# Empty rows by one indirect transfer, spare tiles on a fixed empty tile, the tile table in four steps, and four weight copies on ScalarE

### What does this kernel compute?

```python
x = layernorm(x + attention(x))       # 16 heads of 8 channels, causal, low-rank terms added to both linear layers
x = layernorm(x + experts(x))         # each token goes to 2 of 8 experts
# experts: probs = softmax(x @ router_w); the two largest, divided by their sum, are the token's two gates
# an expert: (silu(x @ gate_proj[e]) * (x @ up_proj[e])) @ down_proj[e], with 352 hidden channels
```

### What was edited?

Five parts, all for the last phase:

1. **Empty rows by GpSimd.** `fills()` now works out one address for each of the 128 partitions (16 partitions for an expert, 8 rows each, so 128 empty rows an expert and not 256). GpSimd issues one indirect transfer that writes 1040 numbers from each partition (`scatter_fills`), between row scatters 2 and 3 of the last sequence. The source `fills_in` lies in memory that attention used, so GpSimd sets it once attention has ended: two memsets ahead of `inverse_deviation(B - 1)`. A mask `own_expert` is made at the start. SyncE's 8 register loads and 8 transfers go, and tiles 13 to 16 no longer stand among them.
2. **Spare tiles** point at the last 128 rows of the last region (`EMPTY_TILE`), written once by SyncE during attention.
3. **Order on GpSimd.** The result scatters 4 and 5 move from ahead of the last sequence's row scatters to behind them, and the waits on `ys_ready` between these are one lower.
4. **The table of the last phase** is worked out in steps 8 to 11 and not in steps 9 to 14.
5. **Weight copies** of tiles 10 to 13 are made by ScalarE (in steps 8 to 11), the others still by VectorE.

```diff
@@ names
+    FILL = E
+    EMPTY_TILE = REGION // P - 1
+        fills_in = take(FILL * ROW).rearrange("p (n c) -> p n c", n=FILL)
+        ACT_WEIGHTS = range(10, 14)
@@ sync
+                if g == 6 + E:
+                    sp.wait_ge(lists_ready, 1)
+                    sp.dma_start(rows_scratch[E * REGION - P:E * REGION, :], fill[:, 0, :]).then_inc(empty_filled, 16)
...
-            for j in range(TILES_FROM[1], TILES_FROM[2] - E // 2):
+            for j in range(TILES_FROM[1], TILES_FROM[2]):
                 load_rows(j)
-            sp.wait_ge(fills_ready, 1)
-            for e in range(E):
-                if e % 2 == 0:
-                    load_rows(TILES_FROM[2] - E // 2 + e // 2)
-                at = sp.value_load(fill_row[0:1, e:e + 1], min_val=e * REGION, max_val=e * REGION + TOKENS)
-                sp.dma_start(rows_scratch[bass.ds(at, 2 * P), :].rearrange("(p a) c -> p (a c)", a=2),
-                             fill[:, :, :].rearrange("p a c -> p (a c)")).then_inc(filled, 16)
             sp.wait_ge(tables_ready[2], 1)
             sp.wait_ge(scattered[B - 1], 2 * TB * 16)
-            sp.wait_ge(filled, 16 * E)
+            sp.wait_ge(filled, 16)
+            sp.wait_ge(empty_filled, 16)
@@ gpsimd
+            pool.memset(own_expert[:, :], 1.0).then_inc(fills_set, 1)
+            pool.wait_ge(fills_set, 1)
+            pool.affine_select(out=own_expert[:, :], in_=own_expert[:, :], compare_op=ALU.is_ge, fill=0.0,
+                               base=0, pattern=[[-(P // E), E]], channel_multiplier=1).then_inc(fills_set, 1)
+            pool.wait_ge(fills_set, 2)
+            pool.affine_select(out=own_expert[:, :], in_=own_expert[:, :], compare_op=ALU.is_ge, fill=0.0,
+                               base=P // E - 1, pattern=[[P // E, E]], channel_multiplier=-1)
...
+            pool.wait_ge(pv_done, G)
+            pool.memset(fills_in[:, :, :], 0.0).then_inc(fills_set, 1)
+            pool.wait_ge(fills_set, 3)
+            pool.memset(fills_in[:, :, C:C + 1].bitcast(I32), NO_ROW).then_inc(fills_set, 1)
+
+            def scatter_fills():
+                pool.wait_ge(fills_ready, 1)
+                pool.wait_ge(fills_set, 4)
+                numbers_of = rows_scratch.rearrange("r (c a) -> (r c) a", a=1)
+                pool.indirect_dma_start(numbers_of, bass.IndirectOffsetOnAxis(fill_row[:, 0:1].bitcast(U32), 0),
+                                        fills_in[:, :, :].rearrange("p n c -> p (n c)"), None).then_inc(filled, 16)
+
             inverse_deviation(B - 1)
             scatter_results(0)
             number_rows(B - 1)
             for j in range(1, FIRST_RESULTS - 2):
                 scatter_results(j)
             gates(B - 1)
-            for j in range(FIRST_RESULTS - 2, FIRST_RESULTS):
-                scatter_results(j)
             scatter_rows(B - 1, 0)
             scatter_rows(B - 1, 1)
-            at = FIRST_RESULTS + 1
-            for n, rows_ in ((0, (2,)), (1, (3, 4)), (2, (5,)), (3, (6, 7))):
+            at = FIRST_RESULTS
+            for n, rows_, result in ((0, (2,), 0), (1, (3, 4), 0), (2, (5,), 0), (3, (6, 7), 2)):
                 pool.wait_ge(ys_ready, at + n)
+                if n == 1:
+                    scatter_fills()
                 for r in rows_:
                     scatter_rows(B - 1, r)
+                for r in range(result):
+                    scatter_results(FIRST_RESULTS - result + r)
@@ scalar
+            def copy_weights(j):
+                e = act.value_load(expert_of[0:1, bass.ds(j, 1)], min_val=0, max_val=E - 1)
+                act.wait_ge(gu_full, j - DEEP + 1)
+                act.activation(GU_now[:, j % DEEP], GUW[:, bass.ds(e, 1), :, :].rearrange("p e w f -> p (e w) f"), ACT.Copy).then_inc(act_weights, 1)
...
+                for j in rows_in_step(s):
+                    if j in ACT_WEIGHTS:
+                        copy_weights(j)
                 if s < ET:
                     silu(s)
@@ vector
-                    link(dve.tensor_scalar(behind_p, first_p, -1.0, finish[:, LISTS - 1:LISTS], ALU.mult, ALU.add))
+                    link(dve.tensor_scalar(behind_p, first_p, -1.0, float(EMPTY_TILE), ALU.mult, ALU.add))
...
             def fills():
                 link(dve.tensor_tensor(fill_f[:, :], counts[:, PHASES - 1], region_f[:, :], ALU.add))
-                dve.tensor_copy(fill_row[:, :], fill_f[:, :]).then_inc(fills_ready, 1)
+                link(dve.tensor_tensor(fill_f[:, :], fill_f[:, :], own_expert[:, :], ALU.mult))
+                link(dve.tensor_reduce(fill_at[:, :], fill_f[:, :], AX_X, ALU.add))
+                dve.tensor_scalar(fill_row[:, :], fill_at[:, :], float(ROW), None, ALU.mult).then_inc(fills_ready, 1)
...
                 if s == 8:
                     fills()
+                    list_lengths(PHASES - 1)
                 if s == 9:
-                    list_lengths(PHASES - 1)
+                    list_ends(PHASES - 1)
+                    lists_passed(PHASES - 1)
                 if s == 10:
-                    list_ends(PHASES - 1)
+                    tiles_lists(PHASES - 1)
+                    tiles_firsts(PHASES - 1)
                 if s == 11:
-                    lists_passed(PHASES - 1)
...
                     tiles_rows(PHASES - 1)
```

More of the change, by code:

```diff
@@ L237, in causal_attention_then_top2_experts @@
         fill_f = sb("fill_f", [P, E])
-        fill_row = sb("fill_row", [P, E], I32)
+        fill_at = sb("fill_at", [P, 1])
+        fill_row = sb("fill_row", [P, 1], I32)
+        own_expert = sb("own_expert", [P, E])
         region_f = sb("region_f", [P, E])
@@ L324, in causal_attention_then_top2_experts @@
         rw_loaded = sem("rw_loaded")
-        fills_ready, filled = sem("fills_ready"), sem("filled")
+        fills_ready, filled, empty_filled, fills_set = sem("fills_ready"), sem("filled"), sem("empty_filled"), sem("fills_set")
+        act_weights = sem("act_weights")
         tables_ready = [sem(f"tables_ready{p}") for p in range(PHASES)]
@@ L624, in _ @@
                       allow_small_or_imprecise_dtypes=True)
-            pool.iota(region_f[:, :], pattern=[[REGION, E]], base=0, channel_multiplier=0,
+            pool.iota(region_f[:, :], pattern=[[REGION - P, E]], base=0, channel_multiplier=FILL,
                       allow_small_or_imprecise_dtypes=True)
+            pool.memset(own_expert[:, :], 1.0).then_inc(fills_set, 1)
[5 more added lines that the diff above has]
+                               base=P // E - 1, pattern=[[P // E, E]], channel_multiplier=-1)
             pool.memset(lower[:, :, :], 1.0).then_inc(ident0, 1)
@@ L1369, in expert_step @@
                 for j in rows_in_step(s):
-                    copy_weights(j)
+                    if j not in ACT_WEIGHTS:
+                        copy_weights(j)
                 if s == 0:
@@ L1378, in expert_step @@
                     fills()
+                    list_lengths(PHASES - 1)
                 if s == 9:
-                    list_lengths(PHASES - 1)
+                    list_ends(PHASES - 1)
+                    lists_passed(PHASES - 1)
                 if s == 10:
-                    list_ends(PHASES - 1)
+                    tiles_lists(PHASES - 1)
+                    tiles_firsts(PHASES - 1)
                 if s == 11:
-                    lists_passed(PHASES - 1)
-                if s == 12:
-                    tiles_lists(PHASES - 1)
-                if s == 13:
-                    tiles_firsts(PHASES - 1)
-                if s == 14:
                     tiles_rows(PHASES - 1)
@@ L1806, in gate_up @@
                     pe.wait_ge(h_ready, s - 1)
-                pe.wait_ge(weights_ready, s + 1)
+                if s in ACT_WEIGHTS:
+                    pe.wait_ge(act_weights, ACT_WEIGHTS.index(s) + 1)
+                else:
+                    pe.wait_ge(weights_ready, s + 1 - sum(j < s for j in ACT_WEIGHTS))
                 for w, full in enumerate((gate_full, gu_full)):
```

### What did one profiled run look like?

The page is one execution under the profiler, slowest core; times in us unless marked ns, Lnnn a source line. Parts: engine busy times, 40 slices in busy tenths (PEclk is TensorE's granted clock), DMA queues, the critical chain, the costliest instruction groups (busy, mean ns, idle before and its releaser), DMA issues.

```text
span 284.5 us, 8291 instructions
## 1 busy us (share of the span) xinstructions
PE 236.7 (83%) x2881; PEld 151.4 (53%) x2881; DVE 209.1 (74%) x548; ACT 163.5 (57%) x281; POOL 187.5 (66%) x329
## 2 busy tenths in 40 slices
PE   4966798899899899998898978999988999999200
PEld 3543323333334334343343428989977999999100
DVE  6578868888897997888879686678965665654870
ACT  3952558887697676968769782453323343443170
POOL 7978567776463778759887682687775664445750
PEclk9999959999999999999999997999999999999755
DMA  5355422334422033331230132021443332115051
GB/s 142 104 139 134 120 63 54 87 94 115 112 80 80 4 99 98 88 89 52 69 108 2 33 84 51 28 76 46 145 121 98 104 94 67 32 49 209 7 163 55
DMA packets 31063, 24.16 MB, mean 85 GB/s; under 512 B 6932, under 2 KB 29047, under 8 KB 31000
## 3 DMA queue, kind: packets, MB, share of 16 engines
q1 hardware_dynamic: 26688, 18.16, 23.2%
q0 software_dynamic: 2864, 4.86, 5.6%
q10 hardware_dynamic: 1472, 0.62, 0.9%
HBM read 10.56 MB, written 6.80 MB: 61 GB/s over the span
## 4 chain that ended last, share of the span: by engine, by line
PE 46%; DVE 13%; ACT 11%; POOL 8%; issue 6%; SPq 6%; DMA 4%; ACTq 1%; DVEq 1%; POOLq 0%
PE slot L1810 13%; PE pvo L1560 7%; DVE negm L1126 7%; ACT Pt L985 5%; PE slot L1540 5%; PE pvo L1821 3%; PE slot L1521 3%; PE slot L1516 3%; PE slot L1821 3%; POOL rows_scratch L706 3%; POOL Pt L679 2%; SPq L394 2%; PE misc L1568 1%; SPq L539 1%; DMA Ks<-early 1%
## 5 line engine op out<-in xcount | busy, mean ns | idle before, releaser
L1126 DVE TENSOR_REDUCE negm<-slot 128x2 f32<-128x1024 f32 (+7 forms) x128 | 90.5, 752 | 17.0 <-PE slot L1521 16.0
L985 ACT ACTIVATE Pt<-slot 128x1024 f32<-128x1024 f32 (+1 forms) x96 | 80.8, 880 | 25.3 <-PE slot L1540 25.2
L1810 PE MATMUL slot<-Pt 128*128 128x128 f32 (+1 forms) x468 | 59.8, 278 | 2.0 <-DVE Pt L1349 2.0
L837 POOL DMA_INDIRECT chosen_scratch<-Ks,Qs x39 | 40.2, 1031 | 27.6 <-ACT Ks L1037 21.1
L1810 PEld LDWEIGHTS slot<-Pt 128*128 128x128 f32 (+1 forms) x468 | 55.2, 186 | 2.2 <-DVE Pt L1349 2.2
L679 POOL TENSOR_SCALAR_AFFINE_SELECT Pt<-Pt 128x512 f32<-128x512 f32 x56 | 35.2, 636 | 25.5 <-ACT Pt L985 25.4
L1560 PE MATMUL pvo<-Pt,V 128*9 128x128 f32 (+3 forms) x512 | 47.3, 443 | 2.3 <-POOL Pt L679 2.3
L706 POOL DMA_INDIRECT rows_scratch<-rows,place x32 | 32.6, 1020 | 16.4 <-PE slot L1810 7.6
L1366 DVE TENSOR_TENSOR Pt<-slot,Pt 128x384 f32<-128x384 f32 x39 | 21.7, 557 | 20.4 <-PE slot L1810 18.3
L1540 PE MATMUL slot<-Qs,Ks 64*128 64x512 bf16 (+3 forms) x256 | 32.1, 307 | 5.4 <-DVE negm L1126 5.2
L1521 PE MATMUL slot<-Ks,Qs 64*64 64x128 bf16 (+7 forms) x512 | 32.3, 292 | 0.0
(11 more groups left out here) (236 smaller groups left out, 363.3 us busy)
## 6 DMA issues: line engine op xcount, KB each, us to landing
Qs<-rows_scratch SPq DMA_DIRECT2D x39, 65.0 KB, 1.9
Qs<-DW SPq DMA_DIRECT2D x12, 128.0 KB, 2.4
Ks<-DW SPq DMA_DIRECT2D x12, 128.0 KB, 2.4
GUW<-in_L_ffn_gate_proj_dram SPq DMA_DIRECT2D x8, 176.0 KB
GUW<-in_L_ffn_up_proj_dram SPq DMA_DIRECT2D x8, 176.0 KB
rows_scratch<-fill SPq DMA_DIRECT2D x8, 130.0 KB, 2.2
X<-in_L_attn_x_dram SPq DMA_DIRECT2D x4, 256.0 KB, 3.2
DW<-in_L_ffn_down_proj_dram SPq DMA_DIRECT2D x8, 128.0 KB
```

The costliest lines, as they stand in the source:

```text
L837: pool.indirect_dma_start(chosen_scratch, bass.IndirectOffsetOnAxis(xg[:, j, C:C + 1].bitcast(U32), 0), ys[:, j, :], None, bounds_check=2 ...
L985: act.activation(p_view(g % 2, kb)[:, h0:h0 + heads, :].rearrange("p (c a) q -> p a c q", a=2), t_view(u, k_slot(g, u)), ACT.Exp, scale=SC ...
L1126: last = dve.tensor_reduce(negm[:, g % 2, :, i], s_view(q_slot(g, u), i, at), AX_X, ALU.max, negate=True)
L1810: last = pe.matmul(slot[n][0:fn, w * T + k * P:w * T + (k + 1) * P], GU_now[:, three, w, f0:f0 + fn], xgT[:, three, :], start=True, stop=True)
```

### How fast was the old version?

| | |
|---|---|
| time, median of 3 runs | 286.59 us (286.4 to 287.41) |
| the profiled execution's own time | 286.31 us |
| its span, first to last instruction | 284.5 us |
| TensorE busy | 236.7 us (83%) |
| VectorE busy | 209.1 us (74%) |
| ScalarE busy | 163.5 us (57%) |
| GpSimd busy | 187.5 us (66%) |
| mean granted TensorE clock | 0.951 of full |

### What was predicted before the run?

TensorE was taken as the bound late in the expert stage, with 3.89 us of long steps within reach. -2.24 - 1.65 + 1.25 + 0.65 = -1.99 gave 284.6 us against the median of 286.59; range 283.8 to 286.8.

### Did it help?

Change in run time: -0.65%.

The changed kernel takes 285.74 us (median of 16 runs, 283.4 to 288.27), the one before 287.36 (median of 16 runs beside them, 285.21 to 288.71). The ratio is 0.9935, with a 95% interval of 0.9906 to 0.9964: 1.0 to 2.7 us faster. It leaves out the two slowest runs of the changed kernel (288.14 and 288.27 us), in which the granted clock was lower (0.940, against 0.949 to 0.961). The forecast was 1.99 us faster.

What follows compares the result with a forecast made beforehand.

Steps and rivals of the forecast that it cites:

- first rival: SyncE's loads of tiles 17 and 18 stay the wait; only 0.4 to 1.3 us won, 285.3 to 286.2; 24%.
- The queue (-2.24): SyncE: empty rows no longer ahead of tiles 13 to 16, so steps 13 and 14 become ordinary; -2.24 us.
- The memsets (+1.25): GpSimd ahead of L685: two memsets delay the last sequence and all after; +1.25 us, 0.9 to 1.6.
- GpSimd's chain: Row scatter 0 at 196.25, eight issues, scatter 7 at 206.7, landing 2.7 later; tile 18 in place at 213.1.
- Step 16 (-1.65 + 0.65): TensorE: step 16 is 1.65 us too long; that goes, but 0.65 is left for tile 18 perhaps late.
- VectorE and ScalarE: VectorE 0.15 us late at `gate_up(12)`, 2 us if it kept the copies; ScalarE nothing, 0.3 at most.
- far ahead: VectorE's table work in steps 8 to 11: ready by 204.5, well before the scatters.
- Loads of 17 and 18 as the wait: SyncE: these tiles' loads still hold TensorE up; only 0.4 to 1.3 us won; 24%.
- The clock: TensorE's longer idle time before the last sequence's transposes lowers its clock; costs 1.6 us, giving 286.2; 8%.
- The dear transfer: GpSimd's one transfer takes 7.7 us if time goes by bytes; kernel slower, 291.4; 11%.

Runs made afterwards that it cites:

- only_queue: Kernel before, with SyncE loading tiles 13 to 16 ahead of the empty rows' transfers; `gate_up(2)` to `gate_up(17)` 38.01 us, before 39.63.
- mem_behind: Changed kernel with its two memsets behind `inverse_deviation(B - 1)`, not ahead; `gate_up(2)` to `gate_up(17)` 37.36 us, changed kernel 37.38.
- mem_free: Changed kernel with memsets earlier, in GpSimd's idle time in sequence 2; `gate_up(2)` to `gate_up(17)` 37.57 us, repeated 36.35; 0.9951 of the time before.
- sp_fills: Changed kernel with SyncE's eight 128-row transfers behind tiles 13 to 16's loads, no indirect transfer or memsets; `gate_up(2)` to `gate_up(17)` 36.03 us; 0.9881 of before.
- dve_copies: Changed kernel with VectorE, not ScalarE, copying the weights of tiles 10 to 13; `gate_up(2)` to `gate_up(17)` 39.19 us, changed kernel 37.38.
- after_again: The changed kernel profiled once more, unedited; `gate_up(2)` to `gate_up(17)` 37.30 us, first time 37.38.
- old_order: Changed kernel with result scatters 4 and 5 back ahead of the row scatters; `gate_up(2)` to `gate_up(17)` 39.45 us, changed kernel 37.38.
- old_table: Changed kernel with the table back in steps 9 to 14, copies still on ScalarE; `gate_up(2)` to `gate_up(17)` 38.55 us, changed kernel 37.38.
- queue_order: Kernel before, with tiles 13 to 16 loaded ahead of empty rows and result scatters 4 and 5 behind row scatters; `gate_up(2)` to `gate_up(17)` 38.02 us.

### Why was the prediction right?

**The time.** The forecast of 284.6 us was 1.99 under the median of three runs, 286.59. The 16 runs of the same kernel gave 287.36, so a part of the distance from 284.6 to the measured 285.74 is the start, not the gain. The time alone doesn't tell the forecast from its first rival, whose gain of 0.4 to 1.3 us overlaps the interval of 1.0 to 2.7; the stage does, with 2.25.

**The queue (-2.24).** Measured -2.25, and `only_queue` gives steps of 2.11 by that edit alone.

**The memsets (+1.25).** 1.08 at step 5, and `mem_behind` moves about the same (0.96) to step 16. The mechanism held, but the size came out of two misses that met. The memsets put L700 1.44 us later after `gate_up(2)` than L685 stood before (6.58 and 5.14), more than 1.25; and L700 ran 0.23 us, not the 0.59 of the earlier trace rows, a short end that I had allowed for. L685 had run beside a weight copy of VectorE (182.12, 0.53 us). In the changed kernel that copy starts at 181.61, beside the wide memset, takes 1.31 us and has ended (182.92) when L700 starts. The runs bear it out: with the memsets elsewhere or gone (`mem_free`, `mem_behind`, `sp_fills`) the instruction takes 0.59 again and the copy 0.53.

**GpSimd's chain.** Row scatter 0 came 19.30 us after `gate_up(2)` (worked out 19.26), scatter 7 at 29.70 (29.71), with gaps of (29.70 - 19.30) / 8 = 1.30. SyncE's wait for scatter 7 ended 2.3 us after its start, not 2.7, and the load of tile 17 went out 0.8 behind. With the four copies back on VectorE (`dve_copies`) the gaps are 1.35. By the Trainium skill ("SBUF — State Buffer", "Who interferes with whom") a VectorE copy in a two-port mode and a GpSimd instruction shut each other out; the traces agree (the copy that took 1.31 us beside the memset as well), but the whole effect of four copies over eight gaps is 0.4 us.

**Step 16 (-1.65 + 0.65).** Measured -1.14, forecast -1.0. The size is right, and in part by luck: the 0.65 stood for a tile 18 that might be late, and it wasn't. It was worked out to be in place 36.11 after `gate_up(2)`. In `after_again`, whose trace has that landing, it was there at 35.64, and in the changed kernel its transpose ran without a wait at 36.09. Still step 16 is 0.5 too long. What is late is `down(14)`. Before, tile 18 landed at 214.96 (213.15 and 1.81) and `down(14)` started 0.90 us behind that:

```profile
215.86 0.93 PE L1821 MATMUL pvo<-DW,Pt 128*128 x6 [0.53 <-issue]
```

It is 0.89 to 0.90 us in `mem_behind`, `old_order` and `old_table` too, where the transpose waited, and in `after_again`, where it didn't. With the loads earlier or TensorE later, step 16 is 2.40 (`sp_fills`, `dve_copies`). Between the transposes and `down` stands a register load; that the stopped queue pays there is how I read it, and no edit tested it.

**VectorE and ScalarE.** The one late place was there, 0.10 for 0.15, and no wait for ScalarE. That the copies pay for the short table is what `dve_copies` shows: +1.81 for my 2.

**What the prediction did not see.** It counted the table as ready "far ahead" and gave its move no worth. It was the next limit: with the old steps the loads wait for it (`old_table`, `queue_order`). The trace of before had it, in a row that I did not weigh, VectorE's timeline at the table's last instruction:

```profile
209.69 0.22 DVE L1269 SCALAR_TENSOR_TENSOR row_of<-expert_f,first_f 128x22 int32<-128x22 f32 x1
```

It ended at 209.91, hidden by a last row scatter that landed at 210.64 (207.34 and 3.3) and empty rows that landed at 211.23. And the largest gain that the runs found lay in not making the indirect transfer: SyncE's eight, once behind the tiles' loads, cost the stage nothing.

**The rivals.** Loads of 17 and 18 as the wait: it is what happens in every run in which GpSimd, a landing or the table is later (`mem_behind`, `mem_free`, `old_order`, `old_table`). The clock: behind step 5 it was low in 1 of the 6 profiled executions with a long step 5, in none of the 8 without; price 2.4 us where I had 1.6. The dear transfer: refuted by its 0.96 us, so the kernel isn't slower.

### What carries over to other kernels?

Before a wait is removed, list every condition that the same instruction stands behind with the time each is met; here three (table, row scatters, empty rows) were met within 1.3 us (209.91 to 211.23), and each edit alone was worth only the distance to the next. Transfers that stand in a queue ahead of loads may be cheapest moved behind them: here that gave 36.0 us, and moving them to GpSimd, the busier engine, 37.3. A small set-up instruction in a full chain cost its length once, at either place in the chain (37.38 and 37.36); ahead of the chain, in the engine's idle stretch, it cost nothing (36.35), unless a load landed late.

### What did the runs show of the hardware?

- GpSimd's indirect transfer took 0.96 us of the engine at 520 and at 4160 bytes a partition (up to 1.30 at 520 beside other work); its landing took 3.7 us, where the row scatters of that kernel took 2.3 to 3.9.
- A load of 65 KB landed after 1.9 us at the median. In the profiled executions tiles 17 and 18 took 1.7 to 2.2 in most, but 2.5 to 3.4 in five, and only in `mem_free` (2.98) was step 16 over half a us longer for it (0.73).
- TensorE's `down` started 0.89 to 0.90 us after the landing that it stood behind, in five traces, though in one of them (`after_again`) the transposes between had run without a wait.
- A weight copy of VectorE took 1.31 us beside the wide memset of GpSimd; in `mem_free`, with the memset elsewhere, the same copy took 0.53.
- An idle time of 1.13 us was followed by the 1.2 GHz level in one of six profiled executions. What sets that one apart is open.
